# A convolution block on eight cores: the order of VectorE's and ScalarE's steps around tile 3, and the place of the output bias's matmuls

## The diff under test

On TensorE `make_b_out` moves from behind `make_w2` to behind `w2_stage(0)`, with its semaphore thresholds. On ScalarE `affine(4)` moves behind `take_t1(2)`. On VectorE `res2(3)`, `res_low(3)`, `split_post`, `res2(4)`, `res_low(5)`, `res2(6)`, `res_low(6)` and `take_b_out` change places with taps and splits. No instruction is added or left out, except that taps are grouped otherwise.

```diff
@@ -368,7 +368,7 @@
                     pe.wait_ge(pi_split, 2)
                 if t == 1:
                     pe.wait_ge(b1_taken, 2)
-                if t == 2:
+                if t == 4:
                     pe.wait_ge(b_out_taken, 1)
                 for c in range(KC):
                     if t > 1:
@@ -421,7 +421,7 @@
             def make_b_out():
 
                 pe.wait_ge(p_copied, 1)
-                wait_for(pe, t1_taken, 1, 2 * KC, 2)
+                wait_for(pe, t1_taken, 3, 2 * KC, 2)
                 for o in range(KC):
                     for q in range(KC):
                         last = mm(b_out_ps[:, BIAS_WIDE * o:BIAS_WIDE * (o + 1)], r_p[:, q, o * 128:(o + 1) * 128],
@@ -502,7 +502,6 @@
             z_stage(2, 1, 2)
             make_w2(0)
             make_w2(1)
-            make_b_out()
             z_stage(3, 0, 1)
             w1_stage(0, 0, 3)
             z_stage(3, 1, 2)
@@ -512,6 +511,7 @@
             t1_stage(3)
             post_stage(0)
             w2_stage(0)
+            make_b_out()
             z_stage(5)
             w1_stage(1, 0, 2)
             z_stage(6)
@@ -690,10 +690,10 @@
             copy_w2(1)
             gelu2(0, 0)
             affine(3)
-            affine(4)
             gelu2(0, 1)
             res_high(3)
             take_t1(2)
+            affine(4)
             take_t1(3)
             affine(5)
             gelu1(1)
@@ -892,28 +892,26 @@
             taps(0, 0, 8)
             res2(2)
             split_g1(0)
-            take_b_out()
             split_w2(0)
             res_low(2)
             split_w2(1)
             taps(1, 0, 2)
+            res2(3)
+            taps(1, 2, 3)
+            res_low(3)
             split_post()
-            taps(1, 2, 3)
-            res2(3)
-            taps(1, 3, 4)
-            res_low(3)
-            taps(1, 4, 5)
+            taps(1, 3, 5)
             split_g2(0, 0)
-            taps(1, 5, 7)
+            taps(1, 5, 6)
             split_g2(0, 1)
-            taps(1, 7, 8)
+            taps(1, 6, 8)
+            res2(4)
             taps(2, 0, 1)
-            res2(4)
             split_g1(1)
+            take_b_out()
             res2(5)
             taps(2, 1, 3)
             res_low(4)
-            res_low(5)
             taps(2, 3, 6)
             split_g2(1, 0)
             taps(2, 6, 7)
@@ -921,13 +919,15 @@
             taps(2, 7, 8)
             taps(3, 0, 1)
             split_g1(2)
+            res_low(5)
             taps(3, 1, 8)
             split_g2(2, 0)
-            res2(6)
             taps(4, 0, 1)
             split_g2(2, 1)
+            res2(6)
+            taps(4, 1, 2)
             res_low(6)
-            taps(4, 1, 3)
+            taps(4, 2, 3)
             split_g1(3)
             taps(4, 3, 8)
             for n in range(7, TILES + LAST_LAG):
```

## The program it belongs to

```python
h = batch_norm(x)
h = irfft2(rfft2(h, norm='ortho') * (alpha_real + 1j * alpha_imag), norm='ortho')
res2 = h
t = conv1x1(h, pi_w, pi_b)                     # 256 -> 256
y = gelu(dwconv3(t, dw_w, dw_b))               # depthwise 3x3
y = conv1x1(y, fpw_w, fpw_b)                   # 256 -> 256
y = gelu(conv1x1(y, ffn1_w, ffn1_b))           # 256 -> 512
y = conv1x1(y, ffn2_w, ffn2_b)                 # 512 -> 256
h = conv1x1(y, po_w, po_b) + res2
out = conv1x1(h, post_w, post_b) + x
```

## The kernel as it stood

| | before |
|---|---|
| time, median of 2 runs | 276.93 us (276.79 to 277.07) |
| the profiled execution's own time | 259.98 us |
| span of its slowest core | 258.2 us (cores: 257.2 to 258.2) |
| TensorE busy (matmuls) | 251.0 us, 97% |
| VectorE busy | 221.6 us, 86% |
| ScalarE busy | 177.1 us, 69% |
| granted TensorE clock | 1.0 |

### Profiler output for the unedited kernel

How to read it: one execution, slowest core, us unless ns; L and a number is a source line. 1 busy time by engine, 2 the same in 40 slices (tenths; PEclk the granted TensorE clock), 3 DMA queues, 4 the chain that set the end, 5 groups by cost and what they waited for, 6 DMA issues and landing times.

```text
span 258.2 us, 3624 instructions; the slowest of 8 cores (257.2 to 258.2 us)
## 1 busy us (share of the span) xinstructions
PE 251.0 (97%) x1298; PEld 220.4 (85%) x1298; DVE 221.6 (86%) x342; ACT 177.1 (69%) x265; POOL 16.1 (6%) x21
## 2 busy tenths in 40 slices
PE   7889998999999999999999999999999999999995
PEld 5688998898888988988889889888898888888895
DVE  3379999999899999999799798897996999878342
ACT  4387799869648687696685876975857585656450
POOL 1000000002100101001001000010010010101000
PEclk9999999999999999999999999999999999999999
DMA  6999445013666562672844605106042051445421
GB/s 143 289 331 313 167 155 160 12 69 44 142 140 163 78 152 84 140 172 22 199 89 78 172 8 105 49 9 143 3 63 90 0 80 76 62 126 99 123 102 51
DMA packets 14520, 29.07 MB, mean 113 GB/s; under 512 B 1167, under 2 KB 12295, under 8 KB 14375
## 3 DMA queue, kind: packets, MB, share of 16 engines
q1 hardware_dynamic: 10960, 22.97, 30.1%
q0 software_dynamic: 3264, 5.74, 15.0%
q10 hardware_dynamic: 279, 0.14, 0.2%
HBM read 22.29 MB, written 6.55 MB: 112 GB/s over the span
## 4 chain that ended last, share of the span: by engine, by line
PE 83%; DVE 8%; issue 3%; DMA 3%; ACT 1%; SPq 0%; DVEq 0%; ACTq 0%
PE out_ps L335 39%; PE f_ps L335 26%; PE t_ps L335 10%; PE z_ps L358 8%; DVE acc_sb L837 5%; DMA g_sb<-in_raw_w 3%; DVE res_l L809 1%; PE out_ps L450 1%; DVE x_sb L800 1%; DVE w_l L822 0%; ACT acc_sb L600 0%; PE t_ps L459 0%; DVE g_l L844 0%; SPq L283 0%; ACT g_h L603 0%
## 5 line engine op out<-in xcount | busy, mean ns | idle before, releaser
L837 DVE SCALAR_TENSOR_TENSOR acc_sb<-t_sb,vecs,acc_sb 128x480 f32<-128x480 f32 (+1 forms) x224 | 139.6, 687 | 0.0
L616 ACT ACTIVATE g_sb<-f_ps,b 128x480 f32<-128x480 f32 (+1 forms) x56 | 35.7, 638 | 37.3 <-PE f_ps L335 37.2
L851 DVE TENSOR_TENSOR g_l<-g_sb,g_h 128x960 fp32r<-128x960 f32 (+1 forms) x28 | 31.1, 1109 | 17.1 <-ACT g_h L620 17.0
L335 PE MATMUL f_ps<-g_h,w_h 128*128 128x480 f32 (+1 forms) x112 | 42.3, 377 | 0.0
L335 PE MATMUL f_ps<-g_h,w_l 128*128 128x480 f32 (+1 forms) x112 | 41.4, 370 | 0.0
L335 PE MATMUL out_ps<-g_l,w_h 128*128 128x480 f32 (+1 forms) x112 | 41.4, 369 | 0.0
L335 PE MATMUL out_ps<-g_h,w_l 128*128 128x480 f32 (+1 forms) x112 | 41.3, 369 | 0.0
L335 PE MATMUL f_ps<-g_l,w_h 128*128 128x480 f32 (+1 forms) x112 | 41.3, 369 | 0.0
L335 PE MATMUL out_ps<-g_h,w_h 128*128 128x480 f32 (+1 forms) x112 | 41.2, 368 | 0.1
L358 PEld LDWEIGHTS z_ps<-toep_sb,xw_sb 120*128 120x128 f32 (+1 forms) x224 | 27.2, 192 | 1.5 <-issue 0.9
L634 ACT ACTIVATE xres_sb<-out_ps,b_out 128x480 f32<-128x480 f32 (+1 forms) x24 | 15.5, 652 | 18.0 <-PE out_ps L335 18.0
(11 more groups left out here) (83 smaller groups left out, 350.1 us busy)
## 6 DMA issues: line engine op xcount, KB each, us to landing
xw_sb<-in_xw SPq DMA_DIRECT2D x12, 512.0 KB, 6.0
x_sb<-in_x SPq DMA_DIRECT2D x12, 480.0 KB, 7.3
out<-xres_sb SPq DMA_DIRECT2D x12, 480.0 KB, 3.7
xres_sb<-in_x POOLq DMA_DIRECT2D x11, 480.0 KB, 5.8
t_sb<-in_raw_w SPq DMA_DIRECT2D x1, 1024.0 KB, 13.4
xw_sb<-in_xw SPq DMA_DIRECT2D x2, 320.0 KB, 6.0
x_sb<-in_x SPq DMA_DIRECT2D x2, 320.0 KB, 7.1
g_sb<-in_raw_w SPq DMA_DIRECT2D x2, 256.0 KB, 3.7
```

The lines of the kernel that those rows point to most:

```text
L335: ins = mm(dst, stat[i][a], mov[i][b], start=(first and i == 0 and p == 0), stop=(last and i == n - 1 and p == len(PASSES) - 1))
L616: activation(g2_sb[:, c, 0:npx(t)], f1_ps[c % 2][:, 0:npx(t)], ACT.Gelu, bias=b1[:, c:c + 1]).then_inc(gelu2_done, 1)
L837: stt(a, t1_rows(tiles, k, dh, dw), tap_w(dh, dw, k), a, ALU.mult, ALU.add) \
L851: tt(g2_l[:, two, 0:npx(t)], g2_sb[:, two, 0:npx(t)], g2_h[:, two, 0:npx(t)].bitcast(f32), ALU.subtract).then_inc(g2_l_done, 1)
```

## A guess before measuring

TensorE, 251.0 of 258.2 us busy, was taken to carry the kernel, so only its waits could change: 276.93 - 0.15 + 2.65 = 279.4 us, range 276.8 to 280.6 us.

## On the chip

The kernel now needs 1.5% more time.

| | before | after |
|---|---|---|
| undisturbed executions, median | 260.07 us (4: 259.48 to 261.41) | 263.87 us (5: 263.49 to 265.62) |
| ratio, 95% interval | | 1.0151 (1.0089 to 1.0213) |
| profiled execution, span of its slowest core | 258.2 us | 262.1 us |
| its cores at clock 1.0 | 257.2 to 258.2 us (8 cores) | 259.9 to 260.2 us (4 cores) |
| its cores at clock 0.993 | none | 261.6 to 262.1 us (4 cores) |

The kernel is slower by 1.5%, 3.9 us, where 0.9% was forecast.

What follows compares the result with a forecast made beforehand.

Steps and rivals of the forecast that it cites:

- the chain of waits: Later stretch: tile 6's res2 3.4 us later holds ScalarE's copies of tile 5's t1; TensorE starts 2.65 us late.
- the sum: Whole kernel: 276.93 us before, less 0.15 us kept early, plus 2.65 us lost later, giving 279.4 us.
- Tile 5's low part: Later stretch, VectorE: this 1.15 us step no longer fills 0.80 us idle time; what follows starts 1.07 us later.
- The early stretch: TensorE's 0.73 us wait for tile 3's low part goes, but tile 1's GELU limits the gain to about 0.15 us.

Runs made afterwards that it cites:

- the early part alone: Changed kernel with tile 5's low part and tile 6's res2 and low part back at their old VectorE places; one comparable execution, 259.70 us.

## Review

### Why the prediction was wrong

It forecast 279.4 us on 276.93 us, 0.9% longer (2.5 us), with at most 280.6 us (1.3%, 3.7 us). Measured were 1.5% (0.9 to 2.1%), 3.9 us. The direction and the chain of waits were right; a term was missing from the sum, and the range was too narrow for it. The main cause of the loss is that TensorE waits 2.36 us, once, for copies on ScalarE that a late step of VectorE holds up; the part that was not forecast is that the clock of half of the cores falls after this wait, for another 1.5 us. (Every operand of a product is used as a high part, which ScalarE makes, and a low part, which VectorE makes from it.)

- **The main cause, forecast.** VectorE's step res2 of tile 6 (the sum of the spectral step) was moved behind two other steps and starts 3.39 us later (3.4 forecast). ScalarE waits for it with tile 6's high part, and behind that, in ScalarE's fixed order, stand the copies of tile 5's t1 (its product with `pi_w`) out of PSUM. TensorE needs that bank and waits 2.36 us. Forecast was a start 2.65 us later than in the kernel before; from tile 1's first feed-forward product to this one it is 36.24 us for 33.64 us, 2.60 us more. Each link was shown by a run: with tile 6's res2 and low part alone moved, the wait was 1.73 us and the cores were 1.7 us longer; with the copies ahead of the high part on ScalarE, and VectorE as in the change, the wait fell to 0.51 us and the ratio from 1.0151 to 1.0031.
- **Tile 5's low part, forecast.** It was to miss VectorE's idle time and to make what follows later by 1.07 us. It does: idle time there is 1.69 us for 0.80, and the wait is 2.36 us and not 1.73 us. With only tile 6's steps put back, 0.73 us of another wait and 1.0 us of span stayed, which went when tile 5's low part was put back as well (cores 257.6 us, 257.7 before).
- **The early stretch, near enough.** Of a wait of 0.73 us, 0.15 us was to be kept as gain. That wait went, and one of 0.22 us behind it, which the forecast did not count; 0.21 us for tile 0's low part and 0.66 us for tile 1's took their place, a gain of 0.08 us. With the early part alone, in one execution, the cores are at 257.6 us, 0.1 us under the kernel before and no more than the spread between cores.
- **The step that failed: the sum, "276.93 - 0.15 + 2.65".** It priced the wait at its length and had no term for the clock. On cores that kept their clock that is right: 260.2 us in the median for 257.7 us, the 2.5 us of the forecast. But on 20 of 40 cores TensorE's granted clock was lower after the wait (0.5 in place of 1.0, or 1.2 GHz in place of 2.4, for about 3 us on the four of them that were profiled), and those 20 are 1.5 us longer (261.7 us). The metric is the slowest of eight cores, and in each of the five executions two to five of the eight had it, so the term counts in full: 2.5 + 1.5 = 4.0 us, for 3.9 us measured. That the wait is the cause is shown: with ten unneeded matmuls in it and the copies as late as ever, the clock fell on none of 40 cores, and the median execution was 1.5 us faster (262.42 us for 263.87).

Busy time misleads here. TensorE was busy for 97% of the span before and after, 251.0 us and 253.6 us on the slowest cores, in a kernel that computes the same. Part of the difference is slow matmuls, not work: after the change the four profiled cores that kept their clock were busy for 251.5 to 252.1 us, the four that lost it for 252.7 to 253.6 us (the eight before: 250.9 to 251.9 us). The Trainium skill ("Trainium Kernel Development and Optimization", Performance Expectations) calls matmul busy time a bad metric of how near a kernel is to its limit, because matmuls are pipelined. The trace agrees, by the same 97% in two kernels of which one takes 1.5% longer; here the clock is a reason besides.

### What to carry to other kernels

Where an engine's program has one fixed order, a step that waits holds all that stands behind it, needed or not: when a step is moved later, follow who waits for it, and then what stands behind that one on its engine, until you reach the engine that sets the time. Put work that is ready (here copies that free a bank) in front of a step that may wait. And when a change adds a wait of some 2 us to a TensorE that is otherwise always busy, price the clock as well as the wait, by the slowest core and not by the typical one: here 1.5 us on top of 2.5 us.

### What the runs showed of the hardware that was not expected

One wait of 2.36 us, in a TensorE that was otherwise busy, was followed by a lower granted clock on 20 of 40 cores that ran the same program (mean clock of the span 0.992 to 0.994), and not on the others; a wait of 1.73 us in the same place on none of 16, and one of 0.51 us on none of 56. The wait does not tell the cores apart: in the profiled execution it was 2.35 or 2.36 us on all eight, on the four whose clock fell to 0.5 and on the four whose clock stayed at 1.0. The fall came at 85.8 us on one core, at once with the first matmul (0.77 us long), and on another (a wait of 2.36 us too, first matmul at 85.23 us and 0.48 us long) only between 86 and 87 us:

```profile
core 5: us, PE busy (x), PEclk, DMA share, GB/s
84.00:85.50 1.50, 0.27 (x1) 1.00 0.00 0
85.50:86.00 0.50, 0.50 (x4) 1.00 0.00 0
86.00:87.00 1.00, 1.00 (x5) 0.63 0.00 0
87.00:88.00 1.00, 1.00 (x4) 0.50 0.03 8
```

What decides on which cores it happens was not tried and stays open, and so does where between 1.73 and 2.36 us it begins.
